# Pair order in the first attention round, and where the selection tests, warm-up products and feed-forward products stand in an eight-core transformer kernel

### What is the reference?

```python
# attention A and the dense part of B, 16 heads of width 8
w = softmax(q @ k.T * 8 ** -0.5); ctx = w @ v
# sparse part of B: of each row of 512 the 102 largest are kept
aw = softmax(Q @ K.T / 64 ** 0.5)
topv, topi = lax.top_k(aw, int(512 * 0.2))
sparse = zeros_like(aw).at[..., topi].set(topv)
sparse = sparse / (sum(sparse) + 1e-9) @ V
x1 = layernorm(src + sig * dense + (1 - sig) * sparse)
y  = layernorm(x1 + relu(x1 @ ff1.T + b) @ ff2.T + b2)
# routed feed-forward: gelu(x @ W1 + b1) @ W2 + b2, for the 256 of 512 tokens with the highest router score
```

### What was edited?

In round A the transposed pair of a step is issued ahead of its score pair. The tests of the bisection spread over steps 1 to 35 instead of 1 to 32, and the pieces for ties and masks move three steps later with them; the max and replace pieces take steps 4 to 37 instead of 6 to 40. A candidate is derived from the one before in two GpSimd operations, with the bit's size halved ahead of the wait. Of the 14 warm-up products after the first feed-forward 4 stay, and 4 stand between the halves of the next turn. In F1 and L1 the first half's output products stand between the two parts of the second half's input products. The masked tiles get separate semaphores for tiles 0, 1 and tiles 2, 3.

```diff
-FIRST_TOP, LAST_TOP = 6, 40
-FIRST_TEST, LAST_TEST = 1, 32
+FIRST_TOP, LAST_TOP = 4, 37
+FIRST_TEST, LAST_TEST = 1, 35
-WARM = {..., "F1": 14, ...}
+WARM = {..., "F1": 4, ...}
...
+                now, then = n % 2 * 2 + b, (n + 1) % 2 * 2 + b
+                if EXP_TESTS < n < TESTS - 1:
+                    pool.wait_ge(sem("cand_ready"), 2 * n + b + 1)
+                    did(pool.tensor_scalar(bits[:, then:then + 1], bits[:, now:now + 1], 0.5, None, ALU.mult))
                 pool.wait_ge(sem("test_done"), 2 * n + b + 1)
...
-                    did(pool.tensor_scalar(gain[:, col], signs[:, col], PASSES, bit, ALU.is_le, ALU.mult))
-                    did(pool.tensor_scalar(level[:, col], gain[:, col], unit[:, col], before[:, col], ALU.mult, ALU.add))
+                    did(pool.tensor_scalar(gain[:, col], signs[:, col], PASSES, 0.5 if n < TESTS - 1 else 1.0,
+                                           ALU.is_le, ALU.subtract))
                     if n < TESTS - 1:
-                        pool.tensor_scalar(cand[:, col], unit[:, col], bit / 2, level[:, col], ALU.mult, ALU.add
+                        pool.tensor_scalar(cand[:, col], gain[:, col], bits[:, now:now + 1], cand[:, col], ALU.mult, ALU.add
                                            ).then_inc(sem("cand_ready"), 1)
...
             def core(r, step):
+                if r == 0:
+                    for n in transposed(r, step):
+                        st_pair(r, n)
                 if step < PAIRS:
                     s_pair(r, step)
...
-                for n in transposed(r, step):
-                    st_pair(r, n)
+                if r:
+                    for n in transposed(r, step):
+                        st_pair(r, n)
...
                         turn_half(h, x1n if k == "L1" else xn[k], f"T_{k}", f"xnT_{k}", ready=f"xn_{k}")
+                        if k == "B" and h == 0:
+                            keep_warm(wide[1], WARM["F1"])
...
+                    into(0, range(FT))
+                    if k == "F2":
+                        pe.wait_ge(sem("y1_ready"), T)
+                        out_of(0)
+                    else:
+                        take("pv", ({"L1": "y1_ready", "F1": "x_ffn1"}[k], tiles))
+                        into(1, range(FT // 2))
+                        out_of(0)
+                        into(1, range(FT // 2, FT))
+                        out_of(1)
```

More of the change, by code:

```diff
@@ L78 @@
 PASSES = 2 * (SEQ - KEEP) - SEQ + 1.5
-FIRST_TOP, LAST_TOP = 6, 40
-FIRST_TEST, LAST_TEST = 1, 32
+FIRST_TOP, LAST_TOP = 4, 37
+FIRST_TEST, LAST_TEST = 1, 35
 VALUES_IN, BIAS_IN = 5, 12
 RAMP_WARM = (0, 1, 1, 1, 1, 1)
-WARM = {"start": 14, "first": 4, "step": 2, "end": 3, "context": 2, "norm": 10, "F1": 14, "sparse_qk": 2, "sparse": 10, "L1": 24}
+WARM = {"start": 14, "first": 4, "step": 2, "end": 3, "context": 2, "norm": 10, "F1": 4, "sparse_qk": 2, "sparse": 10, "L1": 24}
 ROWS_IN = ("bv_A", "bv_B", "bo_A", "bo_B", "bvp", "b2", "ff2b", "g1", "be1", "g2", "be2")
@@ L197, in build @@
         unit = sb("unit", [P, 2])
+        bits = sb("bits", [P, 4])
         level = sb("level", [P, 2])
@@ L420, in update_level @@
                                        ).then_inc(sem("cand_ready"), 1)
[L421 to L425, removed]
+                elif n < EXP_TESTS:
+                    up = 2.0 ** 2 ** (EXP_TESTS - n - 1)
+                    did(pool.tensor_scalar(gain[:, col], signs[:, col], PASSES, up - 1 / up, ALU.is_le, ALU.mult))
+                    pool.tensor_scalar(cand[:, col], gain[:, col], 1 / up, cand[:, col], ALU.add, ALU.mult
+                                       ).then_inc(sem("cand_ready"), 1)
+                elif n == EXP_TESTS:
+                    did(pool.tensor_scalar(gain[:, col], signs[:, col], PASSES, 0.25, ALU.is_le, ALU.mult))
+                    did(pool.tensor_scalar(bits[:, then:then + 1], gain[:, col], 0.25, cand[:, col], ALU.add, ALU.mult))
+                    pool.tensor_scalar(cand[:, col], bits[:, then:then + 1], 3.0, None, ALU.mult
@@ L426, in update_level @@
                                        ).then_inc(sem("cand_ready"), 1)
                 else:
-                    bit = 2.0 ** (EXP_TESTS - n)
-                    before = unit if n == EXP_TESTS + 1 else level
-                    did(pool.tensor_scalar(gain[:, col], signs[:, col], PASSES, bit, ALU.is_le, ALU.mult))
-                    did(pool.tensor_scalar(level[:, col], gain[:, col], unit[:, col], before[:, col], ALU.mult, ALU.add))
+                    did(pool.tensor_scalar(gain[:, col], signs[:, col], PASSES, 0.5 if n < TESTS - 1 else 1.0,
+                                           ALU.is_le, ALU.subtract))
@@ L432, in update_level @@
                     if n < TESTS - 1:
-                        pool.tensor_scalar(cand[:, col], unit[:, col], bit / 2, level[:, col], ALU.mult, ALU.add
+                        pool.tensor_scalar(cand[:, col], gain[:, col], bits[:, now:now + 1], cand[:, col], ALU.mult, ALU.add
                                            ).then_inc(sem("cand_ready"), 1)
                     else:
+                        did(pool.tensor_scalar(level[:, col], gain[:, col], bits[:, now:now + 1], cand[:, col],
+                                               ALU.mult, ALU.add))
@@ L682, in piece @@
                 elif name == "sparse_turn":
-                    pe.wait_ge(sem("sp_kept"), k + 1)
+                    pe.wait_ge(sem("early_kept" if k in EARLY else "late_kept"), k + 1 - (0 if k in EARLY else LATE[0]))
                     pe.wait_ge(sem("max_done"), 2 * PAIRS)
@@ L725, in piece, with into @@
                         pe.wait_ge(sem("act_L1"), 2 * FT)
-                    pe.wait_ge(sem("exp_done"), ITEMS * (1 if k == "F1" else 2))
-                    for h in range(parts):
+                    def into(h, slices):
                         pe.wait_ge(sem("own_turned" if k == "F2" else f"xnT_{k}"), h + 1)
                         tokens = xn_ownT[:, :] if k == "F2" else xnT[k][:, tokens_of(h)]
-                        for f in range(FT):
+                        for f in slices:
                             last = pe.matmul(hidden_at(k, h, f), w_in[:, f * P:(f + 1) * P], tokens,
@@ L734, in piece, with out_of @@
                                 last.then_inc(sem(f"hid_{k}"), 1)
[L735 to L740, removed]
+                    def out_of(h):
                         for f in range(FT):
@@ L747, in piece @@
                                     last.then_inc(sem(f"ffn_{k}"), 1)
+                    pe.wait_ge(sem("exp_done"), ITEMS * (1 if k == "F1" else 2))
+                    into(0, range(FT))
[8 more added lines that the diff above has]
+                        out_of(1)
                     if k != "F2":
@@ L962, in keep @@
             def keep(tiles):
+                group = LATE if tiles == LATE else EARLY
+                kept, scaled = ("late_kept", "late_scaled") if tiles == LATE else ("early_kept", "early_scaled")
                 if tiles == LATE:
@@ L969, in keep @@
                     dve.scalar_tensor_tensor(W[:, i, :], W[:, i, :], 0.0, E[:, i, :], ALU.is_lt if tiles == LATE else ALU.is_gt,
-                                             ALU.mult, accum_out=ssel[:, i:i + 1]).then_inc(sem("sp_kept"), 1)
-                dve.wait_ge(sem("sp_kept"), tiles[-1] + 1)
+                                             ALU.mult, accum_out=ssel[:, i:i + 1]).then_inc(sem(kept), 1)
+                dve.wait_ge(sem(kept), tiles[-1] - group[0] + 1)
                 these = slice(tiles[0], tiles[-1] + 1)
@@ L978, in keep @@
                 dve.tensor_scalar(rsp[:, 0, these], rsp[:, 1, these], sig[:, 3:4], None, ALU.mult
-                                  ).then_inc(sem("sp_scaled"), 1)
+                                  ).then_inc(sem(scaled), 1)
             tie_steps = Steps(dve, "tie_steps")
@@ L1166, in piece @@
                 elif name == "sparse_out":
-                    dve.wait_ge(sem("sp_scaled"), k + 1 if k in EARLY else len(EARLY) + 1)
+                    dve.wait_ge(sem("early_scaled" if k in EARLY else "late_scaled"), k + 1 if k in EARLY else 1)
                     dve.wait_ge(sem("x_dense"), k // TH + 1)
```

### What does the profiler show before the change?

How to read it: one execution, slowest core, us unless ns; L and a number is a source line. 1 busy time by engine, 2 the same in 40 slices (tenths; PEclk the granted TensorE clock), 3 DMA queues, 4 the chain that set the end, 5 groups by cost and what they waited for, 6 DMA issues and landing times.

```text
span 244.8 us, 4813 instructions; the slowest of 8 cores (241.3 to 244.8 us)
## 1 busy us (share of the span) xinstructions
PE 230.2 (94%) x1779; PEld 136.1 (56%) x1797; DVE 180.0 (74%) x391; ACT 147.8 (60%) x334; POOL 81.0 (33%) x224
## 2 busy tenths in 40 slices
PE   7999999999988899999899999999999999898975
PEld 2437667667654477523554545555555334777645
DVE  6488787667743578378876999889898964972766
ACT  2413666556658263638898999999998225406012
POOL 4300006000000222203654767676675585020240
PEclk9999999999999999999958999999998559999999
DMA  6920000000000000000000000000000000000000
GB/s 119 227 96 0 3 3 1 3 0 4 0 3 0 3 0 0 0 3 0 3 1 3 0 3 0 3 0 1 4 0 3 1 0 0 3 0 3 0 0 21
DMA packets 1654, 3.13 MB, mean 13 GB/s; under 512 B 352, under 2 KB 1248, under 8 KB 1632
## 3 DMA queue, kind: packets, MB, share of 16 engines
q1 hardware_dynamic: 1632, 2.83, 5.0%
HBM read 2.70 MB, written 0.13 MB: 12 GB/s over the span
## 4 chain that ended last, share of the span: by engine, by line
PE 71%; DVE 10%; ACT 6%; issue 5%; POOL 3%; DMA 2%; POOLq 1%; SPq 0%; DVEq 0%; ACTq 0%
PE low L582 19%; PE sbank L553 15%; PE pv L616 11%; PE sbank L512 7%; ACT junk L827 3%; PE sbank L731 3%; DMA w_first<-in_first 2%; PE pv L599 2%; ACT pT L775 2%; PE pv L602 2%; PE low L658 2%; PE sbank L692 1%; PE low L744 1%; PE low L677 1%; PE low L512 1%
## 5 line engine op out<-in xcount | busy, mean ns | idle before, releaser
L932 DVE TENSOR_REDUCE mpad<-sbank 128x2 f32<-128x1024 f32 x64 | 77.6, 1221 | 23.7 <-PE sbank L553 23.1
L775 ACT ACTIVATE pT<-low 128x512 f32<-128x512 f32 x122 | 66.4, 592 | 39.9 <-PE low L582 38.6
L582 PE MATMUL low<-qp,kx 32*128 32x256 f32 x488 | 87.2, 419 | 0.9 <-ACT pT L775 0.9
L553 PE MATMUL sbank<-kx,qm 32*128 32x512 f32 x256 | 74.1, 648 | 0.3 <-issue 0.3
L582 PEld LDWEIGHTS low<-qp,kx 32*128 32x128 f32 x488 | 57.2, 193 | 10.9 <-ACT pT L775 3.6
L512 PE MATMUL sbank<-warm 128*128 128x512 bf16 x138 | 42.8, 425 | 3.8 <-issue 2.3
L827 ACT ACTIVATE junk<-E,cand 128x512 bf16<-128x512 f32 x62 | 44.5, 723 | 1.6 <-POOL cand L425 1.2
L616 PE MATMUL pv<-pT,vp 128*32 128x256 f32 x512 | 35.8, 400 | 0.7 <-DVE ctxt L909 0.6
L553 PEld LDWEIGHTS sbank<-kx,qm 32*128 32x128 f32 x256 | 21.2, 185 | 21.7 <-issue 18.8
L512 PEld LDWEIGHTS sbank<-warm 128*128 128x128 bf16 x154 | 13.7, 105 | 25.5 <-issue 16.7
L616 PEld LDWEIGHTS pv<-pT,vp 128*32 128x32 f32 x512 | 13.8, 112 | 18.1 <-issue 10.9
(11 more groups left out here) (205 smaller groups left out, 274.9 us busy)
## 6 DMA issues: line engine op xcount, KB each, us to landing
w_B<-in_B SPq DMA_DIRECT2D x1, 896.0 KB, 10.9
row_pack<-in_rows SPq DMA_DIRECT2D x1, 704.0 KB, 8.1
w_A<-in_A SPq DMA_DIRECT2D x1, 576.0 KB, 10.4
x<-in_x SPq DMA_DIRECT2D x2, 128.0 KB, 3.0
w_first<-in_first SPq DMA_DIRECT2D x1, 206.0 KB, 6.0
out<-x_out SPq DMA_DIRECT2D x2, 64.0 KB, 1.6
colp<-in_colp SPq DMA_DIRECT2D x1, 0.5 KB, 11.2
own_at<-in_own_at SPq DMA_DIRECT2D x1, 1.0 KB, 10.2
```

Of the source, the lines that this page charges most:

```text
L553: last = pe.matmul(sbank[n % 2][:, c, :], qm[g][lines, tokens], kx[K_OF[g]][lines, :], start=True, stop=True)
L582: last = pe.matmul(st_bank(r, item)[:, kt % 2 * HALF:(kt % 2 + 1) * HALF], kx[K_OF[g]][lines, kt * P:(kt + 1) * P], qp[u % 2][lines, :], s ...
L775: act.activation(pT[u % 2][:, j, 2 * a:2 * a + 2, :], st_bank(r, n).rearrange("p (k q) -> p k q", q=HALF), ACT.Exp, scale=SCALE).then_inc( ...
L932: dve.tensor_reduce(lines[:, p % 2 * 2:p % 2 * 2 + 2, ONES_AT[g]], sbank[step % 2][:, :, :], AX.X, ALU.max, negate=True).then_inc(sem("max ...
```

### How long did it take before?

| What | Value |
|---|---|
| time, median of 3 runs | 246.01 us (245.3 to 246.55) |
| the profiled execution's own time | 246.68 us |
| its span, slowest core (all cores) | 244.8 us (241.3 to 244.8) |
| TensorE busy | 230.2 us, 94% |
| VectorE busy | 180.0 us, 74% |
| ScalarE busy | 147.8 us, 60% |
| GpSimd busy | 81.0 us, 33% |
| chain that ended last | PE 71%, DVE 10%, ACT 6%, issue 5%, POOL 3%, DMA 2% |

### Faster or slower?

The edit saved 1.6% of the run time.

The kernel with the change takes 242.12 us (median of 4 runs, 241.89 to 242.72) against 246.19 us for the kernel before; the ratio is 0.9844 with a 95% interval of 0.9811 to 0.9876. The profiled execution took 242.17 us, its slowest core 240.3 us.

What follows compares the result with a forecast made beforehand. The prediction took ScalarE to bound round B, with VectorE close behind. Its terms, -3.4 steps, +5.0 drain, -1.0 round A, -0.5 turn, -0.9 L1, summed to -0.8 us, so 245.2 us; range 240.5 to 248.5.

Steps and rivals of the forecast that it cites:

- the step that failed: Round B: the shorter GpSimd candidate derivation changes little, since ScalarE hardly waits for candidates; no term in the sum.
- Spreading the tests to step 35: Five of the 62 tests leave round B's 32 full steps for the drain: -3.4 us there, +5.0 in the drain.
- the drain: Drain behind round B: later tie counts bring masked tiles to TensorE 12 to 13 us after the turn: +5.0 us.
- The gain in the steps: Round B's full steps: five tests at 0.70 us fewer on ScalarE, about 3.4 us less.
- The condition that the prediction named: Round B: the 3.4 us gain comes only if VectorE lets the steps close up that far.
- the other parts: Small gains outside round B's steps and the drain: round A -1.0, the next turn -0.5, L1 -0.9 us.
- GpSimd's own work on the two tiles: Drain: GpSimd needs 8.7 us for the ties of both tiles, with VectorE about 3 us around it.
- Round A: Round A: the transposed pair first lets exponentials start a little earlier, 1.0 us less over eight units.
- The turn ahead of round B: Warm-up products delay the turn by about a microsecond, of which 0.5 reaches the projection: -0.5 us.
- L1: L1: a quarter of the input products behind the first half's output products; VectorE's chain begins 0.9 us earlier.
- The rival: Drain, sparse products, L1: TensorE at half clock after its wait, about +3 us, 248.2 us; slower by over 0.5%: 0.28.

### Why was the prediction right in direction and wrong in size and cause?

The prediction was 245.2 us with a range of 240.5 to 248.5; 242.12 us lies inside, but the gain was 4.1 us where 0.8 was forecast. The direction did not hang on the step that failed: the change with the long derivation put back still takes 243.86 us, 2.3 us less than the kernel before. That the total came as near as it did is in part luck: the spread of the tests cost over twice what was forecast, and parts that the sum priced low or left out made up for it.

**The main cause** is GpSimd's derivation of the next test's candidate, cut from three dependent operations to two. Put alone into the kernel before, it took the time from 246.2 to 242.1 us, ratio 0.9834 (0.9784 to 0.9885); taken out of the change, it cost 1.7 us (242.12 to 243.86). Round B, from its first to its last row maximum, went from 79.0 us (77.7 on cores whose clock did not fall in it) to 75.3 with the short derivation alone. It acts in two ways. The first ten tests have no exponential between them, and from the fifth on they ran one per 0.97 us, which is the time that GpSimd takes for its three operations; with two operations a pair of tests takes 1.57 us, so the exponentials that TensorE needs begin 1.3 us earlier. Later tests waited too, by less: on the cores whose clock did not fall, the time from the start of a test to the next ScalarE operation was 737 ns in the mean of the eleventh to the sixtieth test before and 705 ns with the short derivation alone, 1.7 us in all. Together the sixtieth test came 2.9 us earlier there and the last row maximum 2.4.

The rest of the gain in round B is TensorE's clock. In the kernel before it fell to half (1.2 GHz instead of 2.4) at about 123 us, for 6.8 us on five of eight cores, and round B took 79.0 to 79.2 us there against 77.7. From 120 to 123 us, ahead of the fall, TensorE was busy 2.13 us of 3 on such a core, with the short derivation alone 3.00. In the profiles every kernel with the long derivation shows such a stretch on some cores (5, 4 and 7 of 8, for 3.4 to 6.8 us) and no kernel with the short one does. The late start is not enough by itself: the three other cores had it too, one of them with TensorE busy 2.14 us in that window, and kept the full clock. From the slowest core of the profile before to the slowest with the short derivation alone there were also 2.1 us less in the drain (29.5 to 27.4 us), where a half-clock stretch of 13.6 us from 188 us on was gone, and 1.7 us more at the end, with a new one at 231 us; nothing shows that these two follow from the derivation.

**The step that failed**: "The shorter GpSimd step changes little, since ScalarE hardly waits for candidates." The page of the kernel before does mark little of such waiting, 1.2 us at 62 tests:

```profile
L827 ACT ACTIVATE junk<-E,cand 128x512 bf16<-128x512 f32 x62 | 44.5, 723 | 1.6 <-POOL cand L425 1.2
```

But this idle time stands in one place, ahead of the fifth to the tenth test (0.38, 0.17 and four times 0.16 us), at 115 to 120 us. That is the head of round B, where TensorE runs out of work until the exponentials behind these tests come, and it is nearly all of the 1.3 us by which they now come earlier. The window from 140 to 186 us, in which ScalarE is busy 46.00 of 46.00 us, lies behind it. Of the 1.7 us at the later tests only 0.5 were idle time. So the step was worth 2.4 us in round B without any change of the clock, and was put at nothing.

**Spreading the tests to step 35** was forecast at −3.4 us in round B and +5.0 in the drain, a loss of 1.6. (Five tests at 0.70 us are 3.5, not 3.4.) The sign was right and the drain too: with the spread taken out of the change the drain went from 31.0 to 26.1 us, 4.9 us, and after the change the second masked tile reaches TensorE 13.3 us after the end of the turn ahead of the tie counts (192.2 to 205.5 us), where 12 to 13 were forecast. The gain in the steps is the term that was mis-sized: 1.7 us (75.3 to 73.6) for 3.4. The condition that the prediction named, that VectorE lets the steps close up, held in part only: ScalarE, busy all of 118 to 178 us with the short derivation alone, was busy 58.88 of these 60 us after the change and waited 1.0 us for TensorE's transposed products, while VectorE was busy 58.82. Which of the two set the pace was not tested apart; with the max pieces at steps 6 to 40 VectorE had 57.86 us of work there, and round B was only 0.2 us shorter. With the long derivation still in place the spread gave 3.5 us (79.0 to 75.5), 2.7 on cores whose clock did not fall in it (77.7 to 75.0). So the gains of the two parts don't add up. Taken out, the spread leaves a kernel of 238.5 us; alone in the kernel before it makes 250.2. It is the part of the change that costs, 3.7 to 4.0 us.

**What the other parts are worth together**: from the kernel before with the short derivation alone (242.14 us) to the change without the spread (238.47 us) the time fell by 3.7 us, where the forecast had 2.4. Between these two kernels round B is the same, 75.3 us; the traces show about 0.6 us less on the way to round B, 1.1 in the drain, 0.8 in L1 and 1.7 at the end, where five cores of the first kernel have TensorE at half clock for 3.4 us and no core of the second does. Only the max pieces among these parts were run apart.

**Why the drain lengthened**: the first tie count waits on VectorE behind the turn of step 37, and GpSimd's work on two tiles and TensorE's turns follow it. With the tie counts at steps 36 and 37 instead of 37 and 38 the second masked tile came 1.8 us earlier in the median (2.2 on one core) and the kernel took 240.55 us, 1.6 less. The rest of the wait is put down to GpSimd's own work on the two tiles by the traces alone: 9.5 us after the change, 9.4 in that run, forecast 8.7 from the kernel before.

**Max pieces over steps 4 to 37** were given no term. In the changed kernel they are worth 1.4 us: with steps 6 to 40 it took 243.5 us and its drain 32.9 us instead of 31.0, with two max operations of 1.28 us ahead of the first tie count.

**Round A**, with the transposed pair first, was forecast at −1.0 us and gave nothing from its first to its last maximum: 55.9 us before, 56.0 after; its first exponential came 0.07 us earlier, its last one 65.7 us behind the first maximum in both. So the term that failed is the earlier exponentials, which the rest of the round did not keep. This part was not run alone.

**The turn ahead of round B**, with fewer warm-up products in front (forecast −0.5), and **L1**, with output products between the input products (−0.9), held: from the first gelu of the first routed feed-forward to the first maximum of round B 0.5 us less (16.7 to 16.2), from L1's first relu to VectorE's first addition to `y1` 4.2 to 3.4 us. The reordering in the first routed feed-forward, which had no term, moved nothing: VectorE's first addition to `x` behind it comes 80.8 us after round A's first maximum in both kernels. All this comes from the traces; none of it was run alone.

**The rival**, that TensorE's wait for the masked tiles brings the half clock and about 3 us more, came true in part: on every core the clock is half from a point between 201 and 205 us on, for 6.8 or 10.2 us, and the sparse products take 0.7 us more in the median (8.7 to 9.4), not 3. At the same time the half-clock stretch that five cores of the kernel before had from 188 us on, 6.8 or 13.7 us long, is gone. What that one hangs on was not settled: the short derivation alone still has one at 184 us on three cores, 6.8 us long.

### What carries over to other kernels?

An engine that is busy 100% of a window can still be paced by a round trip through another engine in the window before it: look at where its small marked waits stand, and compare the time from start to start of one repeated instruction with its own length. Each 128x1 operation of a dependent chain on GpSimd cost 0.31 to 0.44 us here from its start to the next one's, so moving one of three off the chain was worth 1.7 to 4.0 us. When work is moved to later steps, look for what it stands behind there, and time each part of a bundle alone: here a gain of 4.0 us and a loss of 3.7 to 4.0 us, each as measured alone or taken out, were in the same change.

### What did the runs show of the hardware?

- Nearly all of GpSimd's 128x1 operations take 0.21 to 0.34 us in the records. A dependent one starts 0.31 to 0.35 us behind one of 0.21 to 0.27 us, and 0.44 behind one of 0.34.
- VectorE and GpSimd slow each other where both work on 128x512 tiles in SBUF. After the change VectorE's mask with two SBUF inputs took 1.79 us beside a GpSimd operation that began 0.02 us before it; the same mask takes 0.68 to 0.71 us alone. GpSimd's `order` operation took 2.10 us beside such a mask and 1.58 alone. The Trainium skill, page "SBUF — State Buffer", section "SBUF: two separate sides", says that a VectorE operation with two SBUF inputs and a GpSimd operation that reads SBUF share one pair of ports as an exclusive lock, so that the one that starts second blocks. The trace agrees for one pair: the mask that began at 201.47 us ended at 203.26, 0.55 us after the GpSimd operation at 201.45 had ended. It does not for the other: the GpSimd operation recorded first, at 199.27 us, is the one that took 2.10 us, and the mask recorded 0.06 us behind it took its usual 0.69.
- Half-clock stretches of TensorE differ between cores of one run that execute the same program: before the change five of eight cores had one at 122 us, three had none, and the cores' spans ran from 241.3 to 244.8 us. After it they ran from 238.7 to 240.3.
